# Eight-core attention and quantised matmul kernel: first group's loads, K rows and attention steps put in another order

### Which function is being tuned?

```python
x = L0_attn_x                                   # (4, 4096, 1024) float32
xn = _layernorm(x, axis=-1)
x = x + attn(xn, Wq, Wkv, Wk, Wv, Wo, q_g, k_g) + ffn(xn, weight, bias)

# attn: H = 16 heads, HD = 64, LAT = 128, ROPE = 32
q = rms_norm((x @ Wq) per head, q_g)
kv = x @ Wkv
k = rms_norm((kv @ Wk) per head, k_g)           # 32 wide
v_c = (kv @ Wv) per head                        # 32 wide
scores = einsum('bhtr,bhsr->bhts', q[..., :ROPE], k) / sqrt(HD), causal
out = einsum('bhts,bhsd->bhtd', softmax(scores), v_c), padded to 64
return out @ Wo

# ffn: rows of x and of weight are quantised in blocks of 32 to the FP6 grid
# (largest absolute value / 7.5 is the scale), then
out = xd @ wd.T + bias
```

### What was edited?

The order of work changes in three places. While the first stage still runs, it loads the first two quads, the rows for the first unit products and one half of the quantised weight; the two halves of the XT buffer change places, and so do some of the other buffers. In the first stage VectorE scales Q and K rows before it quantises, and the latents of the next chunk come one place later on TensorE and ScalarE. In attention each step is alike: scores of step s, values of step s - 1, then a run of unit products; the runs are spread evenly over the steps of a group (for the first group, which has the products ahead, from step 1). Each unit matmul in the steps is issued as four column tiles of 32; the last 8 units keep the full form.

```diff
@@ _runs
+    runs = [None] * NS
+    for g in range(4):
+        steps = range(F_FROM if g == 0 else G_STEP[g] + 3, G_STEP[g + 1])
+        first, end = {0: (0, 8), 1: (8, 12)}.get(g, (0, 12))
+        total, done, unit, k = 8 * (end - first), 0, 8 * (g - 1), first
+        for i, s in enumerate(steps):
+            want = total if s == steps[-1] else -(-total * (i + 1) // len(steps))
+            n = min(want - done, end - k)
...
@@ sync, first stage
+                if n == 16:
...
+                    load_quad(0)
+                if n == 17:
+                    load_quad(1)
+                if n == 18:
+                    for i in range(2):
+                        e.wait_ge(st_x[i], 16 * 3)
+                    for t in range(4):
+                        e.dma_start(out=A(f_act(t), 1024), in_=s_x[t]).then_inc(fa_ld, 16)
+                if n == 19:
+                    for t in range(2):
+                        e.dma_start(out=A(f_x(t), 1024), in_=d_xo[t]).then_inc(fx_ld[0], 16)
+                if n == 28:
+                    for i in range(2):
+                        e.wait_ge(st_x[i], 16 * 6)
+                    e.wait_ge(p_qb, 14)
+                    load_wd(0)
...
-            stored(8)
-            load_quad(0)
...
-            load_wd(0)
-            store_q(15)
-            stored(NT)
-            load_quad(1)
...
+            load_wd(1)
+            store_q(15)
...
@@ tensor, first stage
-                if i == 3 and 1 <= c < 7:
-                    latents(c + 1)
                 if n >= 4 and n < NT - 1:
                     keys_values(n)
                 if n % 2 == 1 and n >= 3:
                     query_transposes((n - 3) // 2)
+                if i == 3 and 1 <= c < 7:
+                    latents(c + 1)
@@ tensor, unit (ffn_ahead alike)
+                    if tiled:
+                        for c in range(4):
+                            t = mm(bank(bk, 0, 512, 32 * c, 32), A(at + 32 * c, 32),
+                                   A(W + 6144 * half + 512 * k, 512), start, k == 11, tp=(0, 32 * c))
+                    else:
+                        t = mm(bank(bk), A(at, 128), A(W + 6144 * half + 512 * k, 512), start, k == 11)
@@ tensor, attention
-            for b in range(NB):
-                scores(2 * b)
...
-                    unit(u, lo, hi)
-                if DEN_IN[b] is not None:
-                    denominators(DEN_IN[b])
-                if b in F_BLOCK:
-                    ffn_ahead(F_BLOCK[b], 4, 8)
-                scores(2 * b + 1)
-                for s in AV_IN[b]:
-                    values(s)
...
+            for s in range(NS):
+                scores(s)
...
+                if s in DEN_AT:
+                    denominators(DEN_AT[s])
+                if s:
+                    values(s - 1)
+                if RUNS[s] is not None:
+                    u, lo, hi = RUNS[s]
+                    if u < 0:
+                        ffn_ahead(u + 8, lo, hi)
+                    else:
...
+                        unit(u, lo, hi, tiled=True)
@@ scalar, first stage
+                if 4 <= n < NT:
+                    key_values(n)
                 if i == 3 and 1 <= c < 7:
                     latent_copy(c + 1)
-                if 4 <= n < NT:
-                    key_values(n)
@@ vector, first stage
-                if 4 <= n and n + 1 < NT:
-                    stats(n + 1)
                 if qn:
                     query_sums(n // 2 - 1)
                 if 4 <= n < NT:
                     key_sums(n)
+                if 4 <= n and n + 1 < NT:
+                    stats(n + 1)
+                if qn:
+                    query_rows(n // 2 - 1)
+                if 4 <= n < NT:
+                    key_rows(n)
                 if n % 2 == 1 and n >= 3:
                     query_copy((n - 3) // 2)
...
-                if qn:
-                    query_rows(n // 2 - 1)
-                if 4 <= n < NT:
-                    key_rows(n)
-                if t is not None:
                     quant_rows(t)
```

More of the change, by code:

```diff
@@ L82, in _plan @@
             last.append(len(steps) - 1)
-    nb = len(steps) // 2
     quad_of = [4 * s[0] + s[1] for s in steps]
[L85 to L97, removed]
@@ L98, in _plan @@
-    return steps, first, last, quad_of, av_in, den_in, list(range(nxt, len(steps)))
-STEPS, FIRST, LAST, QUAD, AV_IN, DEN_IN, AV_TAIL = _plan()
+    return steps, first, last, quad_of
+STEPS, FIRST, LAST, QUAD = _plan()
 NS = len(STEPS)
-NB = NS // 2
-G_BLOCK = [FIRST[4 * g] // 2 for g in range(4)] + [NB]
-UNIT_RUNS = {1: [2, 1, 1], 2: [3, 3, 2, 2, 2], 3: [2, 2, 2, 2, 2, 1, 1]}
+G_STEP = [FIRST[4 * g] for g in range(4)] + [NS]
+DEN_AT = {LAST[q] + 2: q for q in range(15)}
 def _runs():
[L110 to L118, removed]
+    runs = [None] * NS
[6 more added lines that the diff above has]
+            n = min(want - done, end - k)
+            if n > 0:
+                runs[s] = (unit, k, k + n)
+                done, k = done + n, k + n
+                if k == end:
+                    unit, k = unit + 1, first
+        assert done == total, (g, done, total)
@@ L119, in _runs @@
     return runs
+F_FROM = 1
 RUNS = _runs()
-F_BLOCK = {2 + f: f for f in range(8)}
-UNIT_END = {r[0]: b for b, r in enumerate(RUNS) if r and r[2] == 12}
 def _pairs():
-    pair, den, free, e = [], [None] * 16, [], 0
-    for b in range(NB):
[L131 to L137, removed]
+    pair, den, free = [], [None] * 16, []
+    for s in range(NS):
+        pair.append(len(free))
+        free += [("exp", 2 * s + 1), ("exp", 2 * s + 2)]
+        if s in DEN_AT:
+            den[DEN_AT[s]] = len(free)
+            free.append(("ln", DEN_AT[s] + 1))
@@ L221, in build_nc @@
         e_ln, gain, qg_c, kg_c, e_tie = [A(SM + i, 1) for i in range(5)]
-        KVB = [KV0, KV1]
         ident = A(IDN, 128)
@@ L244, in build_nc @@
         wd_ld = [sem(f"wd_ld{i}") for i in range(2)]
-        fa_ld, fx_ld, st_f = sem("fa_ld"), sem("fx_ld"), [sem(f"st_f{i}") for i in range(2)]
+        fa_ld, fx_ld, st_f = sem("fa_ld"), [sem("fx_ld0"), sem("fx_ld1")], [sem(f"st_f{i}") for i in range(2)]
         xt_ld = [sem(f"xt_ld{i}") for i in range(2)]
@@ L372, in _ @@
                     store_x(job_in(n - 1))
[L374 to L386, removed]
@@ L388, in load_wd @@
-            def load_wd(half):
-                e.dma_start(out=A3(W + 6144 * half, [[512, 8], [1, 512]]), in_=s_w[half]).then_inc(wd_ld[half], 16)
-            stored(8)
-            load_quad(0)
[L393 to L396, removed]
+                if n == 16:
+                    for i in range(2):
+                        e.wait_ge(st_k[i], 16 * 4)
+                        e.wait_ge(st_v[i], 16 * 4)
+                        e.wait_ge(st_q[i], 16 * 2)
+                    load_quad(0)
@@ L407, in _ @@
-            for t in range(4):
-                e.dma_start(out=A(f_x(t), 1024), in_=d_xo[t]).then_inc(fx_ld, 16)
-            load_wd(1)
+            for t in (2, 3):
+                e.dma_start(out=A(f_x(t), 1024), in_=d_xo[t]).then_inc(fx_ld[1], 16)
+            e.wait_ge(st_q[1], 16 * 8)
             for half in range(2):
@@ L429, in store_unit @@
                             in_=A(OUT + 512 * (u % 2), 512)).then_inc(st_o[u % 2], 16)
-            for b in range(NB):
-                if b == G_BLOCK[1]:
+            for n in range(NS):
+                if n == G_STEP[1]:
                     load_tile(0)
                     load_tile(1)
-                for s in AV_IN[b]:
-                    if s == LAST[QUAD[s]] and QUAD[s] + 2 < 16:
-                        e.wait_ge(p_av, s + 1)
-                        load_quad(QUAD[s] + 2)
-                if b in F_BLOCK:
-                    f = F_BLOCK[b]
+                if n and n - 1 == LAST[QUAD[n - 1]] and QUAD[n - 1] + 2 < 16:
+                    e.wait_ge(p_av, n)
+                    load_quad(QUAD[n - 1] + 2)
+                if RUNS[n] is None:
+                    continue
+                u, lo, hi = RUNS[n]
+                if u < 0 and hi == 8:
+                    f = u + 8
                     half, t = f // 4, f % 4
@@ L444, in _ @@
                                 in_=A(f_x(t) + 512 * half, 512)).then_inc(st_f[half], 16)
[L445 to L449, removed]
+                if hi == 12:
+                    store_unit(u)
+                    if u % 2 == 1 and u // 2 + 2 < NO:
+                        load_tile(u // 2 + 2)
             for u in range(24, 32):
@@ L649, in unit @@
                     if k < 8:
-                        lhs = A(AF_ + 1024 * (j % 2) + 128 * k, 128)
+                        at = AF_ + 1024 * (j % 2) + 128 * k
                     else:
                         e.wait_ge(v_nm, 4 * (j // 4) + k - 8 + 1)
-                        lhs = A(AT + 2048 * ((j // 4) % 2) + 512 * (k - 8) + 128 * (j % 4), 128)
-                    t = mm(bank(bk), lhs, A(W + 6144 * half + 512 * k, 512), k == (8 if u < 8 else 0), k == 11)
```

(73 more changed lines are left out.)

46 lines of the change are left out of this document (29 added, 17 removed).

### Where does the old version spend its time?

The page is one execution under the profiler, slowest core; times in us unless marked ns, Lnnn a source line. Parts: engine busy times, 40 slices in busy tenths (PEclk is TensorE's granted clock), DMA queues, the critical chain, the costliest instruction groups (busy, mean ns, idle before and its releaser), DMA issues.

```text
span 1452.2 us, 21685 instructions; the slowest of 8 cores (1438.4 to 1452.2 us)
## 1 busy us (share of the span) xinstructions
PE 1347.6 (93%) x7216; PEld 533.5 (37%) x7216; DVE 968.6 (67%) x893; ACT 703.2 (48%) x977; POOL 181.3 (12%) x100
## 2 busy tenths in 40 slices
PE   7888988998999589999999999999999999999999
PEld 3344444444444334423333333333323323232343
DVE  2666647657656444678888686867787988878600
ACT  1233433333333333556666656565666666656400
POOL 0000000000000112312323030220401203030000
PEclk9989999999999799999999999999999999999999
DMA  8636656456553762421332213040403003010120
GB/s 279 195 121 198 182 146 223 160 158 229 165 161 101 241 230 81 152 84 59 115 116 102 72 68 131 8 160 8 160 9 136 32 26 135 9 37 8 37 87 29
DMA packets 83851, 168.78 MB, mean 116 GB/s; under 512 B 5152, under 2 KB 54560, under 8 KB 79136
## 3 DMA queue, kind: packets, MB, share of 16 engines
q1 hardware_dynamic: 83744, 167.40, 34.4%
HBM read 123.34 MB, written 44.04 MB: 115 GB/s over the span
## 4 chain that ended last, share of the span: by engine, by line
PE 72%; DVE 7%; DMA 6%; issue 5%; ACT 4%; SPq 3%; POOL 2%; DVEq 0%; ACTq 0%; POOLq 0%
PE psB L461 28%; PE psB L462 21%; PE psA L462 13%; PE psA L461 9%; DMA arena<-xo 4%; POOL arena L1076 2%; ACT arena L834 2%; ACT arena L805 1%; DMA s_v<-arena 1%; SPq L311 1%; DVE arena L882 1%; DVE arena L867 1%; DMA s_q<-arena 1%; DVE arena L916 1%; DVE arena L868 1%
## 5 line engine op out<-in xcount | busy, mean ns | idle before, releaser
L999 DVE TENSOR_TENSOR arena<-arena 128x2048 f32<-128x2048 f32 (+7 forms) x292 | 603.3, 2066 | 97.6 <-ACT arena L834 58.7
L461 PE MATMUL psB<-arena 128*128 128x512 f32 (+1 forms) x1088 | 512.4, 612 | 14.1 <-DMA arena<-wkv 7.0
L462 PE MATMUL psB<-arena 128*32 128x512 f32 (+9 forms) x3456 | 456.6, 535 | 18.5 <-POOL arena L1076 15.1
L834 ACT ACTIVATE arena<-psA 128x1024 f32<-128x1024 f32 x344 | 341.9, 1021 | 197.1 <-PE psA L462 101.5
L462 PE MATMUL psA<-arena 32*128 32x512 f32 (+7 forms) x1792 | 322.8, 565 | 13.7 <-DMA arena<-s_v 11.2
L461 PEld LDWEIGHTS psB<-arena 128*128 128x128 f32 x1088 | 198.5, 195 | 287.2 <-issue 285.9
L461 PE MATMUL psA<-arena 128*128 128x512 f32 x496 | 234.7, 628 | 44.7 <-DVE arena L910 21.4
L1076 POOL TENSOR_TENSOR arena<-arena 128x512 f32<-128x512 f32 (+1 forms) x80 | 130.5, 1636 | 1132.1 <-ACT arena L834 1114.1
L462 PEld LDWEIGHTS psB<-arena 128*32 128x32 f32 (+1 forms) x3456 | 138.2, 128 | 265.4 <-issue 255.2
L834 ACT ACTIVATE arena<-psB 128x1024 f32<-128x1024 f32 x168 | 171.6, 1021 | 97.2 <-PE psA L462 93.2
L462 PEld LDWEIGHTS psA<-arena 32*128 32x128 f32 (+1 forms) x1792 | 111.9, 181 | 162.0 <-issue 157.2
(11 more groups left out here) (69 smaller groups left out, 530.3 us busy)
## 6 DMA issues: line engine op xcount, KB each, us to landing
arena<-xt SPq DMA_DIRECT2D x8, 2048.0 KB, 12.0
arena<-xr SPq DMA_DIRECT2D x32, 512.0 KB, 6.5
arena<-xo SPq DMA_DIRECT2D x32, 512.0 KB, 6.3
s_v<-arena SPq DMA_DIRECT2D x32, 256.0 KB, 5.0
s_k<-arena SPq DMA_DIRECT2D x32, 256.0 KB, 3.2
s_x<-arena SPq DMA_DIRECT2D x16, 512.0 KB, 4.0
arena<-s_x SPq DMA_DIRECT2D x16, 512.0 KB, 5.6
out<-arena SPq DMA_DIRECT2D x32, 256.0 KB, 2.4
```

Source lines behind the costliest of these rows:

```text
L461: return e.matmul(out, w, x, start=start, stop=stop)
L462: return e.matmul(out, w, x, start=start, stop=stop, skip_group_check=True, tile_position=tp)
L834: e.activation(A(o, 1024), bank3(2 * (k % 3), 0, [[1, 1024]]), AF.Exp).then_inc(a_e, 1)
L999: t = e.tensor_tensor(a3, a3, A3(src + ec, [[512, 4], [1, w]]), OP.add)
```

### How long did it take before?

| | before |
|---|---|
| median of 3 runs (lowest to highest) | 1483.58 us (1463.26 to 1506.56) |
| the profiled execution's own time | 1453.73 us |
| its span, slowest core | 1452.2 us |
| spans of the 8 cores | 1438.4 to 1452.2 us |
| PE / DVE / ACT / POOL busy | 93% / 67% / 48% / 12% |
| chain that ended last | PE 72%, DVE 7%, DMA 6%, issue 5%, ACT 4% |

### What was predicted before the run?

TensorE was taken to bound both stages, busy 93% of the span, so only idle time and clock could be won: 25 + 12 + 5 - 12 = 30 us, from 1483.6 to about 1453 us, range 1415 to 1488 us.

### Faster or slower?

Run time went up by 3.2%.

The changed kernel takes 1514.25 us (median of 4 runs, 1510.44 to 1518.01) against 1480.78 us before (4 runs, 1463.26 to 1506.56). The ratio is 1.0322, 95% interval 1.0277 to 1.0368: slower. The profiled execution has a span of 1516.6 us, its cores 1502.4 to 1516.6 us. In some executions of either kernel the cores of a die run at a lower granted clock and take longer, and the ratio leaves these out; by it the change costs some 47 us. Each is read on one core, with its clock beside it, or as the mean of the eight cores.

A forecast was written before the change was run, and what follows sets the result against it.

The forecast's parts named there:

- K rows ahead of the quantiser: First stage: scaling K rows on VectorE before quantising, with the later latents, wins 25 of 44.7 us idle before full matmuls.
- The forecast's own rival: First stage: VectorE idles for ScalarE's K scales, delaying the quantiser; mask waits triple; about 1500 us; no separate chance given.
- the tripled mask wait: Attention, within the rival case: TensorE's waits for the mask triple to 45 us.
- the latents' later place: First stage: counted together with the earlier K rows in the 25 us won, without a size of its own.
- Early loads: Where attention begins: loads made earlier remove some 12 of 15.2 us that TensorE waits for values and a first unit result.
- Clock: Where attention begins: the clock slice of 0.7 lies over a TensorE gap; a smaller gap adds 5 us won.
- Column tiles: Attention: four column tiles buy nothing, 0.484 us against 0.487 us for a full matmul record.
- The mask's wait: Attention: TensorE's waits for the mask, 15.1 us before, about double; 12 us lost.
- The term for the even order: Attention: values one step behind scores leave 3.7 to 4.2 us for a 4.5 us chain; 12 us lost in mask waits.

### Why was the prediction wrong?

The prediction was 1453 us, 2% faster; the kernel took 1514.25 us, 3.2% slower than the kernel before (ratio 1.0322). The main cause of the measured outcome is that the change takes away slack between dependent work at two places. The values come only one step behind the scores: with two steps' distance alone the kernel took 1471.96 us, ratio 1.0082. And VectorE scales the K rows before it quantises: with that order alone undone it took 1498.02 us, ratio 1.0158. With both undone and all else as changed it took 1449.33 us, ratio 0.9898.

- **K rows ahead of the quantiser, forecast to win 25 us of the 44.7 us idle ahead of the full matmuls.** This is the step that failed, in sign. It read the wait for the K rows as a matter of VectorE's order alone, with VectorE only 65% busy. The rows came no sooner, because they hang on ScalarE's squares, and ScalarE, in order, now stands for the quantiser (133.4 us of waits ahead of the fp8 conversion, 78.2 before, core 1). On core 1 TensorE's wait for the K rows went from 20.4 to 38.1 us and that for the copies of quantised transposes from 17.1 to 20.2 us. Attention began 29.4 us later than before in the profiles of the two kernels, and 22 us later than with VectorE's order undone when both first stages ran on one chip (519.6 and 497.6 us). So in place of 25 us won the step lost 20 to 30 us. The forecast's own rival said that VectorE would hold up the quantiser and so stall TensorE's transposes, and put that at 1 us for each of 32 tiles; the loss is of that order, but the stall sits at the next keys and at the matmuls behind the copies, 8.5 us of waits in the chunk of four tiles looked at (5.3 before), and in stretches at a clock of 0.50 behind them. The rival's total of 1500 us doesn't follow from its own terms: 1483.6 + 32 for the tiles + 30 for the tripled mask wait - 17 is 1529 us. The forecast counted the latents' later place in the same 25 us; with it undone as well the kernel took 1503.61 us for 1498.02, so it was no cause of the loss.
- **Early loads, forecast to win 12 us where attention begins.** Right in kind: put alone into the kernel before they removed TensorE's 11.2 us wait for the load of values and gave a ratio of 0.9948 (0.9895 to 1.0001), which just reaches no change, and an attention stretch of 864.9 us for 870.6. In that stretch it is about half the size.
- **Clock, forecast to give 5 us.** Wrong in sign. In the changed kernel the clock of the first group is 0.81 on core 1 and 0.80 to 0.82 on all eight from 520 to 600 us, where before it was 0.98 to 1.00; this used up what the loads had won. With the early loads alone it was 1.00 on all eight, so they didn't lower it. In the first stage each wait of 5.5 us is followed by four matmul records that take 3.4 to 3.8 us, for 1.9 us at full clock. A clock that will be granted was taken as a by-product of a smaller gap, and new gaps were not looked for.
- **Column tiles, forecast as worth nothing.** Nearly right in the order of the kernel before: no difference of the whole could be resolved, and the third and fourth group of query rows won 5.0 us together at full clock. In steps all alike they are worth about 2 points: with full unit products there the kernel took 1556.91 us, ratio 1.0522, and the third and fourth group took 29.3 us more.
- **The mask's wait, forecast to double and cost 12 us.** That wait itself came out as forecast, from 15.1 to 26.7 us on core 4. The term for the even order as a whole was mis-sized, because it counted the mask alone. From the first group's end on, core 1's waits for the exponentials went from 3.8 to 17.2 us beside the mask's (14.2 to 23.9 us): steps without a mask come too close as well. The chain was also put too short: forecast at 4.5 us from the scores to the end of the mask, it took 6.5 us where it was looked at, at a clock of 0.81, with a mask of 2.95 us for the 1.64 us reckoned. Taking the distance to two steps shortened the attention stretch by 41.4 us: about 25 us from the end of the first group on, and 16 us in the first group, where the matmuls were longer by their clock and not kept waiting.

What stays open is the clock of the first group of query rows, from 520 to 600 us. It was 0.80 to 0.82 on all cores in the three profiles with column tiles in steps all alike and one step's distance, 0.79 to 1.00 with full products and one step's distance, and 0.97 to 1.00 in both profiles with two steps' distance, while TensorE was busy for nearly the whole of that stretch in all of them. These profiles come from several chips, and of those with the old first stage some ran at 0.80 to 0.81 from 100 to 200 us on all cores where that of the kernel before had 0.90 to 0.98. So the 16 us are shown to go with the distance; that the distance brings them about is not shown.

### What carries over to other kernels?

Before an operation is moved forward on one in-order engine, follow what is moved back behind it, through the other in-order engines, to where it returns; idle share of the moved engine says nothing of that. When a schedule is made regular, count for its tightest step the time from the producer's start to the consumer's place, with every operation that shares the engines between (here mask, bias and two exponentials), and give it another step where buffers allow: here a second step took no buffer more and gave 2.4 points. Test the parts of a composite change one by one; here two of them helped (the loads by 0.5 points, at the edge of what the interval tells from nothing, and the column tiles by about 2 points in this order) and two lost more.

### What did the runs show of the hardware?

The granted clock has a lasting level of 0.81 beside 1.00 and 0.50. It held from 540 to 680 us on core 4 of the changed kernel with TensorE busy 89 to 100% of each 20 us, and the first group took 119 us at 0.81 and 103 us at 0.97 (core 1, with one and with two steps' distance). Which of the levels a stretch gets these runs don't explain.

The Trainium skill, page "TensorE: Matmul & The Clock Gate", section "Seeing it yourself", tells of a limit on peak current that takes a whole die to 13/16 (81.2%) once three of its cores run dense matmuls. The level agrees. That it is the whole die does not: with column tiles in the kernel before, cores 6 and 7 ran at 0.82 to 0.84 from 520 to 600 us while cores 4 and 5 of their die had 0.98. In most executions the mean clock was alike in pairs of cores: in one of the changed kernel it was 0.966 and 0.965, 0.929 and 0.935, 0.930 and 0.933, 0.944 and 0.946 on cores 0 to 7.

With a full matmul between column tiles and row tiles, in place of four column tiles, one step took 0.19 us more (2.05 for 1.86 us, core 0). Over the 116 steps of the fourth group it came to 16.4 us (363.0 less 346.6 us, core 4), 0.14 us each.
